# Idle matmuls on TensorE in the decoder and the tail of a recurrent kernel

### Which function is being tuned?

```python
latent = jnp.concatenate([h_fwd, h_bwd], axis=-1)
rep = jnp.broadcast_to(latent[:, None, :], (x.shape[0], x.shape[1], 2 * H))
dec = _lstm(rep @ Wd + bd, Ud, return_sequences=True)   # 192 steps: z = xw + h @ U
h = h + dec @ Wo + bo
x = _layernorm(h)
weights = (x @ wr + br)[..., 0]                         # ranks pick the kept tokens
y = gelu(x @ w1 + b1) @ w2 + b2                         # for kept tokens, times weight
out = h + (x + y at the kept tokens)
```

### What was edited?

A helper `busy(n, bank)` issues n fp16 matmuls of 384 columns with the identity as weights, whose results nobody reads. In the decoder it runs up to three times between seed and `recur` and up to three times after `recur`; one instead of three where the step has a large fp32 matmul. In the tail it is called at five of the `mlp` pieces and once, with eight, ahead of a wait for the first ranks. The centred block moves from `p_small`, which the idle matmuls now overwrite, to the second half of a block of `p_t`.

```diff
-                    mm(p_small[:, 0:CC], Bc("center"), h2[:, :]).then_inc(S["fcen"], 1)
+                    mm(p_t[:, CC:2 * CC], Bc("center"), h2[:, :]).then_inc(S["fcen"], 1)
...
+            FP32_SLOTS = (1, 2, 6, 7, 8, 9, 11, 12, 13)
+
+            def busy(n, bank):
+
+                for _ in range(n):
+                    mm(bank[:, 128:512], ident16[:, :], Ua[:, 1024:1408])
+
             def dec_body(k, behind, extra={}):
                 for u in range(CH_T):
                     seed(lambda part: zcs[part][:, :], k * CH_T + (T + u))
...
                         mlp(u, k - 1)
                     if u in extra:
                         extra[u]()
+                    elif u != 2 or not behind:
+                        busy(1 if behind and u in FP32_SLOTS else 3, p_small)
                     recur(0, 2, k * CH_T + (T + u), 0)
+                    busy(1 if behind and u == 1 else 3, p_small)
...
+                if u == 6:
+                    busy(8, zA)
                 mlp(u, CHUNKS - 1)
+                busy({1: 2, 2: 3, 6: 3, 9: 2, 12: 3}.get(u, 0), zA)
...
-                    act.activation(sq[:, :], p_small[0:D, 0:CC], ACT.Square).then_inc(S["fsq"], 1)
-                    act.copy(cen[:, :], p_small[0:D, 0:CC]).then_inc(S["cenc"], 1)
+                    act.activation(sq[:, :], p_t[0:D, CC:2 * CC], ACT.Square).then_inc(S["fsq"], 1)
+                    act.copy(cen[:, :], p_t[0:D, CC:2 * CC]).then_inc(S["cenc"], 1)
```

### What did one profiled run look like?

The page is one execution under the profiler, slowest core; times in us unless marked ns, Lnnn a source line. Parts: engine busy times, 40 slices in busy tenths (PEclk is TensorE's granted clock), DMA queues, the critical chain, the costliest instruction groups (busy, mean ns, idle before and its releaser), DMA issues.

```text
span 722.2 us, 29105 instructions
## 1 busy us (share of the span) xinstructions
PE 554.3 (77%) x10362; PEld 458.4 (63%) x10362; DVE 510.5 (71%) x3824; ACT 316.3 (44%) x2000; POOL 80.5 (11%) x275
## 2 busy tenths in 40 slices
PE   7997999888878888888876576776776776677774
PEld 5765878666777777777765455555565555555553
DVE  4787888898777777777776565665665565666577
ACT  2686555555555555555553233333333333333330
POOL 7684021000000000000000010011011011001100
PEclk9998555555555555555555555555555555555555
DMA  8990000000000000000000000000000000000001
GB/s 334 394 382 4 4 3 3 4 3 4 4 1 0 0 0 0 0 0 0 0 2 2 2 1 1 0 0 0 0 0 0 0 0 0 0 0 0 1 1 23
DMA packets 5764, 21.20 MB, mean 29 GB/s; under 512 B 2625, under 2 KB 2755, under 8 KB 3654
## 3 DMA queue, kind: packets, MB, share of 16 engines
q1 hardware_dynamic: 4134, 19.65, 6.9%
q0 software_dynamic: 768, 0.53, 0.3%
q10 hardware_dynamic: 800, 0.20, 0.1%
HBM read 19.99 MB, written 0.39 MB: 28 GB/s over the span
## 4 chain that ended last, share of the span: by engine, by line
DVE 36%; PE 30%; ACT 18%; issue 9%; POOL 5%; DMA 1%; DVEq 0%; ACTq 0%; POOLq 0%
PE zA L508 15%; ACT p_x L1175 11%; DVE prod L1503 9%; DVE G L1509 8%; DVE ha L1522 8%; ACT G L1169 6%; DVE H L1523 4%; PE p_a L508 4%; DVE hb L1528 4%; PE zB L508 2%; PE p_b L508 2%; PE p_x L508 2%; POOL emb L397 2%; PE p_t L508 2%; PE p_small L508 1%
## 5 line engine op out<-in xcount | busy, mean ns | idle before, releaser
L1175 ACT ACTIVATE p_x<-G 128x8 f32<-128x8 f32 x576 | 103.8, 180 | 217.9 <-DVE G L1509 217.9
L508 PE MATMUL zA<-ha,Ua 128*128 128x8 f16 x1149 | 113.3, 175 | 71.5 <-DVE ha L1522 68.9
L1503 DVE SCALAR_TENSOR_TENSOR prod<-G 128x16 f32<-128x16 f32 x576 | 101.0, 175 | 81.0 <-ACT G L1169 77.7
L1522 DVE TENSOR_TENSOR ha<-osc,p_x 128x8 f16<-128x8 f32 x576 | 93.6, 162 | 86.3 <-ACT p_x L1175 82.7
L508 PEld LDWEIGHTS zA<-ha,Ua 128*128 128x128 f16 x1149 | 81.5, 104 | 113.9 <-DVE ha L1522 105.6
L1169 ACT ACTIVATE G<-zA 128x24 f32<-128x24 f32 x384 | 73.0, 190 | 127.8 <-PE zA L508 125.9
L508 PE MATMUL zA<-ha,Ul 128*128 128x8 f16 x1149 | 105.3, 168 | 0.0
L1509 DVE SCALAR_TENSOR_TENSOR G<-prod 128x8 f32<-128x8 f32 x576 | 95.8, 166 | 6.6
L1515 DVE TENSOR_SCALAR osc<-G 128x8 f32<-128x8 f32 x576 | 94.2, 164 | 0.0
L508 PE MATMUL zA<-hb,Ua 128*128 128x8 f16 x1149 | 92.0, 174 | 0.5 <-DVE hb L1528 0.2
L508 PEld LDWEIGHTS zA<-ha,Ul 128*128 128x128 f16 x1149 | 85.4, 108 | 0.1
(11 more groups left out here) (296 smaller groups left out, 1585.6 us busy)
## 6 DMA issues: line engine op xcount, KB each, us to landing
X<-xg SPq DMA_DIRECT2D x8, 1024.0 KB, 9.7
XT<-xt SPq DMA_DIRECT2D x8, 1024.0 KB, 13.7
ca<-packa SPq DMA_DIRECT2D x2, 512.0 KB, 13.9
ca<-packa SPq DMA_DIRECT2D x1, 768.0 KB, 13.4
ca<-packa SPq DMA_DIRECT2D x1, 264.5 KB, 3.4
emb<-table,hidx POOLq DMA_INDIRECT x16
ca<-packa SPq DMA_DIRECT2D x1, 221.5 KB, 13.7
out<-fin SPq DMA_DIRECT2D x2, 96.0 KB, 1.9
```

The lines of the kernel that those rows point to most:

```text
L508: return pe.matmul(o, l, r, start=start, stop=stop, skip_group_check=True)
L1175: act.activation(tc[d], G[d][:, 1 - par, 0, :], ACT.Tanh, scale=0.5).then_inc(L["tanhc"][d], 1)
L1503: v.scalar_tensor_tensor(prod[d][:, :, :], G[d][:, par, 2:4, :], 1.0, G[d][:, par, 0:2, :], ALU.add, ALU.mult).then_inc(L["prod"][d], 1)
L1522: v.tensor_tensor(ha[d][:, :], osc[d][:, :], tc[d], ALU.mult).then_inc(L["ha"][d], 1)
```

### How fast was the old version?

| what | before |
|---|---|
| median of 3 runs | 723.7 us (722.59 to 724.84) |
| the profiled execution's own time | 724.05 us |
| its span in the profile | 722.2 us |
| mean granted TensorE clock over the span | 0.545 |
| busy PE / DVE / ACT | 554.3 / 510.5 / 316.3 us |
| chain that ended last, by engine | DVE 36%, PE 30%, ACT 18%, issue 9% |

### Faster or slower?

The edit cost 0.98% of the run time.

The changed kernel took 731.61 us (median of 4 runs, 729.06 to 732.13) against 724.27 us of the kernel before: a ratio of 1.0098, interval 1.0067 to 1.0128. It is slower by about 7 us. The profiled execution is the fastest of the four, 729.06 us, with a span of 727.2 us, 5.0 us more than before.

A forecast was written before the change was run, and what follows sets the result against it. It took the decoder's chain of 192 dependent steps, about 310 us and mostly VectorE and ScalarE, as the bound. Sum: 723.7 - 17 (decoder) - 1.5 (tail) + 3 (start), about 708 us, 8 in 10 between 697 and 722.

The forecast's parts named there:

- the idle matmuls raise the clock: Decoder: idle matmuls fill TensorE's waits of 0.26 and 0.54 us per step, so the clock rises soon after the start.
- the full clock shortens the stretch from the `hb` matmuls to the tanh of the gates: Each decoder step: the 0.27 us from hb's matmuls to ScalarE shrinks by 0.09 us, times 192, about 17 us.
- the clock stays up: Decoder: once risen from 1.2 GHz soon after the decoder begins, the clock was expected to stay up.
- a clock that falls again and again: Rival, decoder: steps bound by TensorE, about 850 us, or some 740 if down a tenth to a fifth; slower 0.15.
- six idle matmuls just fit at full clock: Decoder step: six take 0.96 us, within about 1.14 us of which the seeds want some 0.1.
- the start costs 2 to 4 us: First few decoder steps: at half clock six idle matmuls take 1.92 us, losing about 0.7 us per step.
- the tail gives back 1 to 2 us: Tail: its fp32 matmuls, some 3 us of its chain, give back 1 to 2 us.

### Why was the prediction wrong?

The prediction forecast 708 us; the kernel took 731.61 us, against 724.27 us before. In its steps:

- That the idle matmuls raise the clock: right. It was 0.50 in the decoder before and stood at 1.00 within some ten microseconds of the decoder's start.
- That the full clock shortens the stretch from the `hb` matmuls to the tanh of the gates, 0.27 us, by "0.09 us, times 192, about 17 us": this step failed, and with it the forecast of a gain. The stretch is 0.27 us at either clock, and the whole from the start of `hb` to the tanh 0.50 us at either. With all idle matmuls moved ahead of the recurrence it was still 0.49 us at full clock, so idle matmuls queued right behind those with `hb` aren't the reason. A plain step went from 1.62 to 1.61 us. In these traces eight-column matmuls are nearly all fixed time: their records are 168 ns at half and 166 ns at full clock, and they start 27 and 25 ns apart. The prediction had the figure for that, 0.17 us for an 8-column matmul; it took this off a 512-column one that ran at near full clock, as the fixed part, and then still took a third off 0.27 us that consist mostly of it. The Trainium skill, TensorE: Matmul & The Clock Gate, section Single matmul latency, gives the constant part as about 183 ns at 1.2 GHz and 166 ns at 2.4 GHz. At full clock the trace is near that (166 ns for a whole 8-column matmul); at half clock it has 168 ns, 15 ns less than that constant, and the measurement decides. The same page of the Trainium skill, section "Wait — 56ns, not 53.3ns?", states that starts never come closer than about 25 ns however few the columns. The trace agrees: 25 ns at full and 27 ns at half clock.
- That the clock stays up: wrong, and this is the main cause of the slower time. In five of the ten chunks that run in the middle of the decoder it fell to half shortly after steps 1 and 2, where the change runs fewer idle matmuls: one behind the recurrence of step 1 and none ahead of that of step 2. Then six idle matmuls of 0.32 us each at half clock bind the step, and two steps took 2.1 to 2.3 and 2.35 us instead of 1.61. That is 5.1 us in the profiled execution, whose span is 5.0 us longer than before. With three more idle matmuls per chunk in those two steps, and nothing else altered, the clock stayed at 1.00 through all ten chunks and the kernel took 723.55 us, the same as the kernel before (ratio 1.0000, 0.9987 to 1.0013; the changed kernel had 1.0098). The prediction had named a clock that falls again and again as the strongest rival and gave it too little weight, for it looked only at plain steps, not at those with fewer idle matmuls.
- That six idle matmuls just fit at full clock: right in plain steps (1.61 us), wrong in step 3 of each chunk, where an fp32 matmul stands ahead of three of them: 1.77 us. With one idle matmul there instead of three, and steps 1 and 2 filled as well, the kernel took 721.27 us, a ratio of 0.9973 (0.9960 to 0.9985). There the chunks 2 to 10, where nothing was held up, were each 0.2 to 0.3 us shorter than before; over twelve such chunks the full clock would be worth some 3 us, an estimate, in place of the 17 us of the forecast.
- That the start costs 2 to 4 us: right, 1.33 us in chunk 0, where two steps took 2.35 us each, and 0.97 us ahead of it.
- That the tail gives back 1 to 2 us: a little less, 0.77 us. Its fp32 matmuls did get shorter, 128-column records from 462 to 300 ns, but most of the tail's chain is VectorE, and three idle matmuls lie on it themselves, for 0.59 us.

What stays open: why the clock fell in five chunks and not in the five others with the same instructions, and how often it fell in the three executions that were not profiled and took up to 3 us longer.

### What carries over to other kernels?

Before clock is bought with idle work, ask what the critical path would gain: in this kernel an 8-column matmul is nearly all fixed time (168 ns at half clock, 166 ns at full), and a doubled clock was worth 0.01 us of a 1.62 us step. Idle matmuls that fit a wait only at full clock are a risk: here a stretch that is fed thinner than the rest let the clock fall in five chunks of ten, and then they were themselves the bound until it came back. So look at the steps with the least work for TensorE, not at the typical one.

### What was not expected of the hardware?

The clock fell although TensorE never stood idle for long: in the step ahead of the fall it was busy for 1.40 of 1.61 us by its records. The same instructions, with the same 1.40 of 1.61 us in chunk 2, passed without a fall at the head of five other chunks. In the encoder of the kernel before, matmuls of few columns kept TensorE busy for 82.58 of 100 us by its records (200 to 300 us), at a granted clock of 0.50 throughout.
